# Softmax attention: the first head pair's q and k are loaded group by group inside the projection, and a piece is loaded by eight DMAs in place of ten

## The chip, the cores and the metric

One core of one Trainium2 chip runs the whole program. The metric is the device time of one execution in microseconds (us). A core has five engines that run their own instruction streams and meet at semaphores: TensorE (PE, matrix products; PEld is its weight load), VectorE (DVE), ScalarE (ACT), GpSimd (POOL) and SyncE (SP), which here issues nearly all DMAs. The DMAs themselves are carried by 16 DMA engines.

## The reference, cut to what matters

The program is a chain of six stages over 4096 tokens of 256 features (mixture of experts, linear attention, experts, spiking FFN, softmax attention, spiking FFN). The change touches only the softmax attention:

```python
def _L1_attn_ref(h, Wqvk, Wo):
    B, S, D, H = (2, 512, 256, 16)
    HD = D // H
    ...
    qvk = (h @ Wqvk).reshape(b, s, 3, H, HD)
    q, v, k = (qvk[:, :, 0], qvk[:, :, 1], qvk[:, :, 2])
    scores = jnp.einsum('bshi,bthi->bsth', q, k)
    mask = jnp.where(jnp.arange(s)[None, :] > jnp.arange(s)[:, None], jnp.float32(-jnp.inf), jnp.float32(0.0))
    scores = scores + mask[None, :, :, None]
    scores = scores / math.sqrt(d)
    weights = jax.nn.softmax(scores, axis=2)
    wv = jnp.einsum('bsth,bthi->bshi', weights, v).reshape(b, s, d)
    return wv @ Wo
```

Here it runs on one sequence of 4096 tokens, with 16 heads of 16 features, causal, in float32.

## The kernel before

`stage_softmax_attention` has three parts, each in a scope of its own that ends in a clearing of its semaphores and a barrier of all engines.

**`softmax_project`** (names `soft4p_...`, L1455 on) goes over the tokens in G = 8 groups of 512. For each group PE computes four blocks j of q and k features (L1525) into PSUM, ACT copies a block's high part into `parts[j]` (L1562), DVE the rest (L1616, semaphore `part2`), and SP stores both (512 KB) to the DRAM tensor `qk_parts` (L1490, semaphore `stored[j]`). ACT may write `parts[j]` of the next group only when `stored[j]` says that the last store of it has landed (L1561). So there are 32 stores. After its four q and k blocks, a group has four products for v. The layer norm in front of it has one small `pow` on POOL for each group (L1501).

**`softmax_heads`** (names `soft4h_...`, L1697 on) works on heads in 8 pairs. For a pair, `qs[k]` and `ks[k]` (k alternates between two buffers) hold for each of the two heads h a block of partitions that starts at 64h: 16 rows of q's high part, again 16 of the high part, 16 of the rest (`qs`), and 16 of k's high part, 16 of the rest, 16 of the high part (`ks`). `load` fetches a pair in PIECES = 8 pieces of 512 tokens; a piece takes ten DMAs, five for each head: three of 16 rows x 2 KB into `qs` (L1826), one of 32 rows into `ks` (L1828) and one of 16 rows into `ks` (L1829). SP loads pair 0 before anything else, and each later pair during the pair ahead of it. Rows of ones in `ks` from partition 64h + 32 on are set once by POOL (L1864, four memsets) before any load, since the load overwrites some of them.

PE first waits for two small mask tiles, made by ACT from DMAs (L1818, L2060), and for a tile of zeros (L1868); it writes zeros to `op` with one product (L2027), waits for the whole first pair, and then runs the first maxima:

```python
            pe.wait_ge(const_done, 3)
            pe.matmul(op[:, :], zeros[:, 0:P], zeros[:, 0:HN], start=True, stop=True).then_inc(m["op_zeroed"], 1)
            pe.wait_ge(qk_in[0], LOAD)
            for n, item in first_places():
                item_of(0, 0, (0, *item), n, n % A_RING)
```

`first_places` gives the first 40 score tiles of pair 0 (token groups 0 to 3), whose row maxima DVE takes (L2114), and four "turn" items, in which POOL splits the maxima (L1883, L1886), PE turns them (L1961), DVE copies them out (L2124) and SP sends them into `qs` (L1836). Then the steady program runs: scores (L1997), exponentials on ACT (L2072), values (L2021), while maxima of later tiles and of the next pair fill PE's gaps. POOL builds v of a pair with its column of ones (`take_v`, L1875) ahead of its first use.

**`softmax_output`** (names `soft4o_...`) is the last product.

## Time and profile before

| | us |
|---|---|
| median of three runs | 3585.96 |
| lowest and highest of them | 3576.43, 3588.81 |
| the profiled execution, its own time | 3579.29 |
| its span (first to last instruction) | 3577.6 |
| PE busy | 3223.1 (90%) |
| DVE busy | 2411.9 (67%) |
| ACT busy | 2067.1 (58%) |
| POOL busy | 1074.3 (30%) |

The busy shares are averages over six stages. The change concerns the stretch between the end of the projection and the first maxima of the softmax heads, from about 1580 us to 1757 us after the span's start, and to a small degree the loads of the later pairs.

### The profile page before, as it was taken

To read this page: it belongs to the slowest core of one execution; us is meant where nothing else is said; L and a number is where in the kernel's file an instruction comes from. 1 tells how busy PE (TensorE), PEld (TensorE's weight loads), DVE (VectorE), ACT (ScalarE), POOL (GpSimd) and SP (SyncE) were. 2 spreads that over 40 slices of the span, in tenths; PEclk is the share of its full clock that TensorE was granted. 3 is DMA by queue.
4 is the path that set the end of the run, shared out by engine and by line. 5 is a ranking of instruction groups with operands and counts; after the bars stand their busy time and mean duration, and the time that the engine had idled before them with its cause. 6 is when DMAs were issued, how large, how long until landed. Compare 5 with 4: busy or idle time off the path is not lost. (4 is left out here: it accounts for less than half of the span.)

```text
span 3577.6 us, 70894 instructions
## 1 busy us (share of the span) xinstructions
PE 3223.1 (90%) x25849; PEld 2112.4 (59%) x25849; DVE 2411.9 (67%) x3594; ACT 2067.1 (58%) x4119; POOL 1074.3 (30%) x1155
## 2 busy tenths in 40 slices
PE   4999969996999968874699999999999999999897
PEld 3899969994889957764233333333333333333787
DVE  6343456556433439982688888888787888884499
ACT  2355522222345546642277777777687777778575
POOL 1666643311656557522010101010101111110254
PEclk8999989997999979987599999999899999999998
DMA  5355420000255521024010101000000101000000
GB/s 206 115 177 171 159 62 25 27 4 13 88 168 175 175 94 42 15 81 145 18 29 6 28 6 29 11 24 15 16 24 11 28 7 33 2 2 2 27 19 30
DMA packets 122444, 206.71 MB, mean 58 GB/s; under 512 B 18544, under 2 KB 75888, under 8 KB 122096
## 3 DMA queue, kind: packets, MB, share of 16 engines
q1 hardware_dynamic: 109808, 168.53, 15.0%
q0 software_dynamic: 12288, 33.57, 2.9%
q8 instruction: 215, 3.52, 0.4%
q14 instruction: 133, 1.09, 0.1%
HBM read 127.58 MB, written 73.92 MB: 56 GB/s over the span
## 5 line engine op out<-in xcount | busy, mean ns | idle before, releaser
L2114 DVE TENSOR_REDUCE soft4h_top<-soft4h_ap 128x2 f32<-128x1024 f32 (+3 forms) x1152 | 1257.5, 1132 | 269.7 <-PE soft4h_ap L1935 180.8
L2072 ACT ACTIVATE soft4h_p<-soft4h_st 128x512 f32<-128x512 f32 (+3 forms) x2304 | 1175.4, 560 | 358.2 <-PE soft4h_st L1997 304.4
L1997 PE MATMUL soft4h_st<-soft4h_qs,soft4h_ks 50*128 50x512 f32 (+3 forms) x2304 | 788.0, 444 | 3.3 <-issue 3.3
L1935 PE MATMUL soft4h_ap<-soft4h_ks,soft4h_qs 48*128 48x512 f32 (+3 forms) x2304 | 711.8, 446 | 71.3 <-DMA soft4h_ks<-soft_qk_parts 41.5
L2021 PE MATMUL soft4h_op<-soft4h_p,soft4h_vh 128*17 128x256 f32 (+1 forms) x8704 | 713.9, 382 | 8.4 <-ACT soft4h_op_sb L2082 8.1
L1997 PEld LDWEIGHTS soft4h_st<-soft4h_qs,soft4h_ks 50*128 50x128 f32 x2304 | 338.1, 187 | 491.0 <-ACT soft4h_p L2072 393.6
L547 DVE TENSOR_TENSOR experts_h<-experts_h 128x512 fp32r<-128x512 f32 x248 | 211.9, 868 | 399.4 <-ACT experts_h L521 399.4
L1935 PEld LDWEIGHTS soft4h_ap<-soft4h_ks,soft4h_qs 48*128 48x128 f32 x2304 | 313.3, 190 | 143.9 <-DVE soft4h_top L2114 90.3
L468 PE MATMUL experts_yp<-moe_first,experts_h 128*128 128x256 f32 x1984 | 366.1, 283 | 0.0
L2021 PEld LDWEIGHTS soft4h_op<-soft4h_p,soft4h_vh 128*17 128x17 f32 x8704 | 151.8, 95 | 315.1 <-ACT soft4h_p L2072 152.7
L468 PEld LDWEIGHTS experts_yp<-moe_first,experts_h 128*128 128x128 f32 x1984 | 309.4, 188 | 0.7
L1902 POOL TENSOR_SCALAR_AFFINE_SELECT soft4h_p<-soft4h_p 128x256 f32<-128x256 f32 x256 | 103.7, 406 | 614.9 <-ACT soft4h_p L2072 614.4
L468 PE MATMUL experts_yp<-moe_second,experts_h 128*128 128x256 f32 x992 | 278.2, 280 | 0.0
L520 ACT ACTIVATE experts_h<-experts_hp 128x512 f32<-128x512 f32 x248 | 148.2, 598 | 187.9 <-PE experts_hp L461 187.9
L711 PE MATMUL spikes_yp<-spike_first,spikes_h 128*128 128x256 f32 x1024 | 217.4, 293 | 10.3 <-POOL spikes_h L837 10.3
L837 POOL TENSOR_TENSOR spikes_h<-spikes_h 128x512 fp32r<-128x512 f32 (+1 forms) x144 | 177.7, 1235 | 153.5 <-ACT spikes_h L769 142.9
L461 PE MATMUL experts_hp<-experts_xb,moe_first 128*128 128x512 f32 x736 | 202.2, 396 | 4.1 <-DVE experts_xb L552 4.1
L1883 POOL TENSOR_TENSOR soft4h_neg_parts<-soft4h_neg,soft4h_zero 128x8 fp32r<-128x8 f32 x64 | 12.7, 198 | 603.8 <-DVE soft4h_neg L2118 603.8
L468 PEld LDWEIGHTS experts_yp<-moe_second,experts_h 128*128 128x128 f32 x992 | 187.1, 189 | 0.7
L697 PE MATMUL spikes_bank<-spike_xT,spike_first 128*128 128x512 f32 (+1 forms) x576 | 154.9, 393 | 32.8 <-DVE spike_xT L895 32.7
L711 PEld LDWEIGHTS spikes_yp<-spike_first,spikes_h 128*128 128x128 f32 x1024 | 173.8, 196 | 15.3 <-POOL spikes_h L837 7.9
L429 POOL DMA_INDIRECT slots_x<-moe_xn,core_slot x128 | 126.9, 991 | 147.6 <-POOLq L31 109.2
(246 smaller groups left out, 4946.5 us busy)
## 6 DMA issues: line engine op xcount, KB each, us to landing
moe_raw<-in_up SPq DMA_DIRECT2D x48, 512.0 KB, 5.2
moe_raw<-in_dn SPq DMA_DIRECT2D x48, 512.0 KB, 3.7
experts_xr<-slots_x SPq DMA_DIRECT2D x46, 512.0 KB, 4.6
slots_y<-moe_xn SPq DMA_DIRECT2D x46, 512.0 KB
soft_qk_parts<-soft4p_parts SPq DMA_DIRECT2D x32, 512.0 KB, 2.8
soft4h_qs<-soft_qk_parts SPq DMA_DIRECT2D x384, 32.0 KB
slots_x<-route_blank SPq DMA_DIRECT2D x23, 512.0 KB, 15.0
soft4h_ks<-soft_qk_parts SPq DMA_DIRECT2D x128, 64.0 KB
```

Source lines behind the costliest of these rows:

```text
L461: mm = pe.matmul(hp[f][:, :], w[:, c * F + f * P:c * F + (f + 1) * P], v[c], start=(k == 0), stop=(k == 5))
L468: mm = pe.matmul(yp[t // 2][:, t % 2, :], a[:, f, t * P:(t + 1) * P], b[:, f * D:(f + 1) * D], start=(f == 0 and k == 0), stop=(f == FT - ...
L520: act.activation(h[:, f, :], hp[f][:, :], ACT.Silu)
L547: dve.tensor_tensor(h2[:, f, :], h[:, f, :], h1[:, f, :].bitcast(F32), ALU.subtract).then_inc(h_split, 1)
L697: mm = pe.matmul(bank_of(("up", n))[:, 0:tiles * P], w[:, at:at + P], v[:, c, cols], start=(k == 0), stop=(k == 5))
L711: mm = pe.matmul(yp[g % 2][:, t, :], a[:, f % HT, t * P:(t + 1) * P], b[:, f * D:(f + 1) * D], start=(f == 0 and k == 0 and t % 2 == 0), s ...
L837: pool.tensor_tensor(h2[:, n % HT, 0:cols], h[:, n % HT, 0:cols], h1[:, n % HT, 0:cols].bitcast(F32), ALU.subtract).then_inc(h_split, 1)
L1935: return pe.matmul(ap[slot][:, h, 0:width], qs[k][b:b + KA, t * P:(t + 1) * P], ks[k][b:b + KA, c * N:c * N + width], start=True, stop=c ! ...
L1997: pe.matmul(bank[h][:, lo:N], ks[k][b:b + KS, kt * P:(kt + 1) * P], qs[k][b:b + KS, g * N + lo:(g + 1) * N], start=True, stop=True).then_i ...
L2021: mm = pe.matmul(op[strip:strip + M, lo:HN], vh[k][:, kt, h, :], p[i % P_RING][:, h, qh * HN + lo:(qh + 1) * HN], start=(kt == 0), stop=(i ...
L2072: act.activation(p[i % P_RING][:, h, lo:N], st[(2 * i + h) % ST_RING][:, lo:N], ACT.Exp, scale=SCALE).then_inc(m["exp_done"], 1)
L2114: dve.reduce_max(top[g % 2][:, :, t % TG, c:c + 1], ap[slot][:, :, 0:width], AX_X).then_inc(m["a_free"], 1)
```

## The change

The q and k buffers, the masks, the zeros and a new semaphore `first_in` are allocated outside both parts and handed to both (`shared`). In the projection SP sets out the two mask DMAs right after the weights', POOL sets the four blocks of ones after its third to sixth `pow` and the zeros at the end, and ACT converts the masks after its first four copies of transposed tiles. After the four stores of group g (from g = 1 on) SP waits until the stores of group g - 1 have landed, and loads piece g - 1 of pair 0. The heads part loads only piece 7, and PE waits at its start for pieces 0 to 6 and for piece 7 only ahead of the first tile of token group 7. `load_pair`, used for every pair, fetches the second and third block of `qs` with one DMA of 32 rows, so that a piece takes eight DMAs, four for each head. The stage's own scope now holds a semaphore, so it ends in a clearing and a barrier; the constants of counting follow.

```diff
+def load_pair(sp, qk_parts, qs, ks, HD, pair, cols, sem):
+
+    for h in range(2):
+        rows = bass.ds((pair * 2 + h) * HD, HD)
+        b = 64 * h
+        sp.dma_start(qs[b:b + HD, cols].bitcast(F32), qk_parts[0, 0, rows, cols]).then_inc(sem, 16)
+        sp.dma_start(qs[b + HD:b + 3 * HD, cols].bitcast(F32), qk_parts[0, 0:2, rows, cols]).then_inc(sem, 16)
+        sp.dma_start(ks[b:b + 2 * HD, cols].bitcast(F32), qk_parts[1, 0:2, rows, cols]).then_inc(sem, 16)
+        sp.dma_start(ks[b + 2 * HD:b + 3 * HD, cols].bitcast(F32), qk_parts[1, 0, rows, cols]).then_inc(sem, 16)
+
+PAIR_DMAS = 8
...
@@ def softmax_project
         def _(sp):
             sp.dma_start(w_raw[:, :, :], ins["swqvk"].rearrange("p (c n) -> p c n", c=DC)).then_inc(w_in, 16)
+            for n, name in enumerate(("hide_qk2", "ident2")):
+                sp.dma_start(shared["mask_raw"][:, n, :, :], ins[name]).then_inc(mask_in, 16)
             for g in range(G):
                 for j in range(4):
                     sp.wait_ge(m["part2"], g * 4 + (j + 1))
                     dst = qk_parts[j // 2, :, (j % 2) * P:(j % 2 + 1) * P, g * N:(g + 1) * N]
                     sp.dma_start(dst.rearrange("a p n -> p a n"), parts[j][:, :, :].bitcast(F32)).then_inc(stored[j], 16)
+                if g == 1:
+                    sp.wait_ge(ones_set, 2)
+                if g:
+                    for j in range(4):
+                        sp.wait_ge(stored[j], 16 * g)
+                    load_pair(sp, qk_parts, qs[0], ks[0], HD, 0, slice((g - 1) * N, g * N), shared["first_in"])
             for j in range(4):
                 sp.wait_ge(stored[j], 16 * G)
...
                 pool.tensor_tensor(ln["rstd"][:, at], var[:, at], half_neg[:, :], ALU.pow).then_inc(rstd_done, 1)
+                if 2 <= q < 6:
+                    k, h = divmod(q - 2, 2)
+                    b = 64 * h + 2 * HD
+                    pool.wait_ge(rstd_done, q + 1)
+                    pool.memset(ks[k][b:b + 32, :].bitcast(F32), 1.0).then_inc(ones_set, 1)
+                    pool.wait_ge(ones_set, q - 1)
+            pool.memset(shared["zeros"][:, :], 0.0).then_inc(const_done, 1)
...
             for t in range(TT):
                 turned_out(t)
+            act.wait_ge(mask_in, 32)
+            for n, dst in enumerate(("hide_qk", "ident")):
+                act.activation(shared[dst][:, :, :], shared["mask_raw"][:, n, :, :], ACT.Copy).then_inc(const_done, 1)
...
@@ def softmax_heads
-            sp.wait_ge(ones_set, 4)
-            for piece in range(PIECES):
-                load(0, 0, piece)
+            load(0, 0, PIECES - 1)
...
-                for h in range(2):
-                    b = 64 * h + 2 * HD
-                    pool.memset(ks[k][b:b + 32, :].bitcast(F32), 1.0).then_inc(ones_set, 1)
-                    pool.wait_ge(ones_set, 2 * k + h + 1)
                 pool.memset(vh[k][:, :, :, HD:M], 1.0).then_inc(m["vh_ready"], 1)
                 pool.wait_ge(m["vh_ready"], k + 1)
-            pool.memset(zeros[:, :], 0.0).then_inc(const_done, 1)
...
-            pe.wait_ge(const_done, 3)
             pe.matmul(op[:, :], zeros[:, 0:P], zeros[:, 0:HN], start=True, stop=True).then_inc(m["op_zeroed"], 1)
-            pe.wait_ge(qk_in[0], LOAD)
+            pe.wait_ge(first_in, LOAD - PIECE)
...
+                    if not waited and any(last_piece(item) for item in items):
+                        waited = True
+                        pe.wait_ge(qk_in[0], PIECE)
```

How this stands in the instruction streams: on SP, in the kernel before, between the projection's weights (L1485) and the first pair's loads, where `soft4h_qs` and `soft4h_ks` are the pair's buffers and `x3` or `x32` says how many instructions of one kind follow each other:

```order
L1485 DMA soft4p_w_raw<-in_swqvk 128x1536
L1490 DMA soft_qk_parts<-soft4p_parts 128x2x512 x32
L1461 UNCONDITIONAL_BRANCH
L1815 UNCONDITIONAL_BRANCH
L1818 DMA soft4h_mask_raw<-in_hide_qk 128x256
L1818 DMA soft4h_mask_raw<-in_ident 128x256
L1826 DMA soft4h_qs<-soft_qk_parts 16x512 x3
L1828 DMA soft4h_ks<-soft_qk_parts 32x1x512
L1829 DMA soft4h_ks<-soft_qk_parts 16x512
```

and the same place of the changed kernel, from the weights to the stores of group 2 (its names are `soft_qs` and `soft_ks`, its stores L1511):

```order
L1504 DMA soft4p_w_raw<-in_swqvk 128x1536
L1506 DMA soft_mask_raw<-in_hide_qk 128x256
L1506 DMA soft_mask_raw<-in_ident 128x256
L1511 DMA soft_qk_parts<-soft4p_parts 128x2x512 x8
L1442 DMA soft_qs<-soft_qk_parts 16x512
L1443 DMA soft_qs<-soft_qk_parts 32x1x512
L1444 DMA soft_ks<-soft_qk_parts 32x1x512
L1445 DMA soft_ks<-soft_qk_parts 16x512
L1442 DMA soft_qs<-soft_qk_parts 16x512
...
L1511 DMA soft_qk_parts<-soft4p_parts 128x2x512 x4
```

The 32 stores, which stood together, are now 8, and then six times 4, with eight loads between them; seven pieces stand ahead of the end of the projection, two DMAs of a head's four have 32 rows, and the masks stand ahead of all stores.

On POOL, at the start of the heads part of the kernel before (the four `soft4h_ks` memsets are the ones), the last of the two rounds and what follows it:

```order
L1864 MEMSET soft4h_ks 32x4096 x2
L1866 MEMSET soft4h_vh 128x64
L1868 MEMSET soft4h_zeros 128x512
L1869 MEMSET soft4h_zero 128x1
L1875 TENSOR_TENSOR soft4h_vh<-soft4v_v,soft4h_zero 128x64x16
```

and in the changed kernel, from the projection's third `pow` to the same place of the heads:

```order
L1528 TENSOR_TENSOR soft4p_ln_rstd<-soft4p_ln_var,soft4p_half_neg 128x4 x3
L1533 MEMSET soft_ks 32x4096
L1528 TENSOR_TENSOR soft4p_ln_rstd<-soft4p_ln_var,soft4p_half_neg 128x4
L1533 MEMSET soft_ks 32x4096
...
L1535 MEMSET soft_zeros 128x512
L1479 UNCONDITIONAL_BRANCH
L30 ISA
L1884 UNCONDITIONAL_BRANCH
L1887 MEMSET soft4h_vh 128x64 x2
L1889 MEMSET soft4h_zero 128x1
L1895 TENSOR_TENSOR soft4h_vh<-soft_v,soft4h_zero 128x64x16
```

The four memsets of ones moved between the `pow`s of the projection and the zeros to its end; at the start of the heads two short memsets of `vh` and one of a column are left ahead of `take_v`.

## Rows read from the trace of the kernel before

**Rows 1.** Windows by stage: busy us of each engine, TensorE clock, DMA share, GB/s

```profile
1580.00:1650.00 70.00, 70.00 (x419) 60.77 (x418) 49.24 (x139) 37.10 (x87) 5.62 (x6) 1.00 0.61 227
1660.00:1711.00 51.00, 0.39 (x1) 0.10 (x1) 0.00 (x0) 0.00 (x0) 10.94 (x8) 0.50 0.27 62
1711.00:1757.00 46.00, 31.39 (x149) 14.76 (x150) 40.58 (x46) 0.00 (x0) 1.20 (x6) 0.50 0.00 1
```

**Rows 2.** Timeline of PE: start, duration, line, operation, [idle before, releaser]

```profile
1576.15 2.90 PE L1525 MATMUL soft4p_qp<-soft4p_xT,soft4p_w 128*128 128x512 f32 x6 [1.02 <-DVE soft4p_xT L1598]
...
1636.93 1.64 PE L1525 MATMUL soft4p_qp<-soft4p_xT,soft4p_w 128*128 128x512 f32 x6
...
1648.58 3.04 PE L1538 MATMUL soft4p_vp<-soft4p_w,soft4p_xT 128*128 128x256 f32 x24
1669.36 0.39 PE L2027 MATMUL soft4h_op<-soft4h_zeros 128*128 128x256 bf16 x1 [17.73 <-POOL soft4h_zeros L1868]
1711.26 0.47 PE L1935 MATMUL soft4h_ap<-soft4h_ks,soft4h_qs 48*128 48x128 f32 x2 [41.51 <-DMA soft4h_ks<-soft_qk_parts]
```

**Rows 3.** Timeline of SP's DMA issues, same stretch

```profile
1636.74 13.76 SPq L1490 DMA_DIRECT2D soft_qk_parts<-soft4p_parts  x8
...
1668.47 1.27 SPq L1826 DMA_DIRECT2D soft4h_qs<-soft_qk_parts  x3
...
1706.29 1.35 SPq L1826 DMA_DIRECT2D soft4h_qs<-soft_qk_parts  x3
1707.67 0.62 SPq L1828 DMA_DIRECT2D soft4h_ks<-soft_qk_parts  x1
1708.34 0.41 SPq L1829 DMA_DIRECT2D soft4h_ks<-soft_qk_parts  x1
1717.74 42.66 SPq L1836 DMA_DIRECT2D soft4h_qs<-soft4h_neg_rows  x7
```

**Rows 4.** Timeline of POOL at the start of the heads

```profile
1653.99 7.07 POOL L1864 MEMSET soft4h_ks<- 32x4096 f32 x2 [27.16 <-POOLq L31]
...
1668.77 0.53 POOL L1868 MEMSET soft4h_zeros<- 128x512 bf16 x1
...
1669.60 1.89 POOL L1875 TENSOR_TENSOR soft4h_vh<-soft4v_v,soft4h_zero 128x1024 f32<-128x1024 f32 x1 [0.26 <-POOL soft4h_zero L1869]
```

**Rows 5.** Timeline of DVE: a group's first and last part, and the next group's first

```profile
1594.17 0.69 DVE L1616 TENSOR_TENSOR soft4p_parts<-soft4p_qp,soft4p_parts 128x512 fp32r<-128x512 f32 x1 [0.26 <-ACT soft4p_parts L1562]
...
1626.69 0.69 DVE L1616 TENSOR_TENSOR soft4p_parts<-soft4p_qp,soft4p_parts 128x512 fp32r<-128x512 f32 x1 [0.95 <-ACT soft4p_parts L1562]
...
1636.02 0.69 DVE L1616 TENSOR_TENSOR soft4p_parts<-soft4p_qp,soft4p_parts 128x512 fp32r<-128x512 f32 x1 [3.15 <-ACT soft4p_parts L1562]
```

**Rows 6.** Windows: length, TensorE clock, mean busy share of 16 DMA engines, GB/s

```profile
1597.00:1597.25 0.25, 1.00 0.66 246
1597.25:1597.50 0.25, 1.00 0.07 25
1648.00:1652.00 4.00, 1.00 1.02 378
1668.50:1711.00 42.50, 0.50 0.32 74
1710.50:1711.00 0.50, 0.50 0.06 21
1768.00:1769.50 1.50, 0.50 0.30 66
1773.75:1774.00 0.25, 0.50 0.13 49
```

**Rows 7.** Timeline of ACT around the projection's first block

```profile
1579.09 0.60 ACT L1562 ACTIVATE soft4p_parts<-soft4p_qp 128x512 fp32r<-128x512 f32 x1 [3.54 <-PE soft4p_qp L1525]
```

**Rows 8.** Timeline of POOL and SP at the heads' end and the output's start

```profile
3306.41 0.40 POOL L1894 TENSOR_TENSOR soft_o_all<-soft4h_og,soft4h_rden 128x128 f32<-128x128 f32 x1 [2.02 <-DVE soft4h_og L2137]
3307.66 0.36 SPq L2178 DMA_DIRECT2D soft4o_wo<-in_swo  x1
```

More of the change, by code:

```diff
@@ L1445, in stage_softmax_attention, with softmax_project @@
         s = Scope(nc, ctx, stage)
-        o_all = s.sb("o_all", [P, T, H, HD])
-        with ExitStack() as mid:
-            sv = Scope(nc, mid, f"{stage}v")
-            v = sv.sb("v", [P, T, H, HD])
-            softmax_project(nc, core, f"{stage}p", ins, qk_parts, v, H, HD)
-            softmax_heads(nc, core, f"{stage}h", ins, qk_parts, v, o_all, H, HD)
+        v = s.sb("v", [P, T, H, HD])
+        shared = dict(qs=[s.sb(f"qs{k}", [P, Tok], F32R) for k in range(2)],
+                      ks=[s.sb(f"ks{k}", [P, Tok], F32R) for k in range(2)],
+                      mask_raw=s.sb("mask_raw", [P, 2, 2, P]), hide_qk=s.sb("hide_qk", [P, 2, P], BF16),
+                      ident=s.sb("identb", [P, 2, P], BF16), zeros=s.sb("zeros", [P, 4 * P], BF16),
+                      first_in=s.sem("first_in"))
+        softmax_project(nc, core, f"{stage}p", ins, qk_parts, v, shared, H, HD)
+        o_all = s.sb("o_all", [P, T, H, HD])
+        softmax_heads(nc, core, f"{stage}h", ins, qk_parts, v, shared, o_all, H, HD)
         softmax_output(nc, core, f"{stage}o", ins, o_all, H, HD)
-def softmax_project(nc, core, stage, ins, qk_parts, v, H, HD):
+def softmax_project(nc, core, stage, ins, qk_parts, v, shared, H, HD):
     T, x = core["T"], core["x"]
+    qs, ks = shared["qs"], shared["ks"]
     TT = 4
@@ L1694, in heads_plan, with softmax_heads @@
     return steps, [i[1:] for items in at for i in items if i[0] == 1], at, ends
-def softmax_heads(nc, core, stage, ins, qk_parts, v, o_all, H, HD):
+def softmax_heads(nc, core, stage, ins, qk_parts, v, shared, o_all, H, HD):
     T = core["T"]
@@ L1729, in ends_group, with last_piece @@
         return item[1] == "max" and item[2] % TG == TG - 1 and item[3] == item[2] // TG
+    def last_piece(item):
+        return item[0] == 0 and item[1] == "max" and item[2] // TG == G - 1
     DONE = (-1, "out", G - 1, 0)
@@ L1772, in softmax_heads @@
         s = Scope(nc, ctx, stage)
-        qs = [s.sb(f"qs{k}", [P, Tok], F32R) for k in range(2)]
-        ks = [s.sb(f"ks{k}", [P, Tok], F32R) for k in range(2)]
+        qs, ks, first_in = shared["qs"], shared["ks"], shared["first_in"]
+        hide_qk, ident, zeros = shared["hide_qk"], shared["ident"], shared["zeros"]
         vh = [s.sb(f"vh{k}", [P, T, 2, M]) for k in range(2)]
@@ L1816, in _ @@
         def _(sp):
-            for n, name in enumerate(("hide_qk2", "ident2")):
-                sp.dma_start(mask_raw[:, n, :, :], ins[name]).then_inc(mask_in, 16)
             def load(pair, k, piece):
-                cols = slice(piece * N, (piece + 1) * N)
-                for h in range(2):
-                    rows = bass.ds((pair * 2 + h) * HD, HD)
-                    b = 64 * h
-                    for n, part in enumerate((0, 0, 1)):
-                        sp.dma_start(qs[k][b + n * HD:b + (n + 1) * HD, cols].bitcast(F32), qk_parts[0, part, rows, cols]).then_inc(qk_in[k], 16)
-                    src = qk_parts[1, 0:2, rows, cols]
-                    sp.dma_start(ks[k][b:b + 2 * HD, cols].bitcast(F32), src).then_inc(qk_in[k], 16)
-                    sp.dma_start(ks[k][b + 2 * HD:b + 3 * HD, cols].bitcast(F32), qk_parts[1, 0, rows, cols]).then_inc(qk_in[k], 16)
+                load_pair(sp, qk_parts, qs[k], ks[k], HD, pair, slice(piece * N, (piece + 1) * N), qk_in[k])
             def maxima(pair, k, g, place):
@@ L1861, in _ @@
             for k in range(2):
-                for h in range(2):
-                    b = 64 * h + 2 * HD
-                    pool.memset(ks[k][b:b + 32, :].bitcast(F32), 1.0).then_inc(ones_set, 1)
-                    pool.wait_ge(ones_set, 2 * k + h + 1)
                 pool.memset(vh[k][:, :, :, HD:M], 1.0).then_inc(m["vh_ready"], 1)
                 pool.wait_ge(m["vh_ready"], k + 1)
-            pool.memset(zeros[:, :], 0.0).then_inc(const_done, 1)
             pool.memset(zero[:, :], 0.0).then_inc(zero_set, 1)
@@ L2032, in body @@
             def body(pair, k, half, has_prev, has_next):
-                entered = False
+                entered, waited = False, has_prev
                 for i in range(NS):
                     items = here(at[i], has_prev, has_next)
+                    if not waited and any(last_piece(item) for item in items):
+                        waited = True
+                        pe.wait_ge(qk_in[0], PIECE)
                     if not entered and any(item[0] > 0 for item in items):
                         entered = True
-                        pe.wait_ge(qk_in[1 - k], (half + 1 + k) * LOAD)
+                        pe.wait_ge(qk_in[1 - k], (half + 1) * LOAD + k * PIECE)
                     placed = [(item, ring_base(pair) + places[has_prev, has_next][item],
@@ L2057, in _ @@
         def _(act):
-            act.wait_ge(mask_in, 32)
-            for n, dst in enumerate((hide_qk, ident)):
-                act.activation(dst[:, :, :], mask_raw[:, n, :, :], ACT.Copy).then_inc(const_done, 1)
             act.sem_inc(m["exp_done"], 3)
```

10 lines of the change are left out of this document (4 added, 6 removed).

## The prediction, on record before the changed kernel was run

> **What bounds the kernel now.** I read the windows by stage first, then the timelines of PE, SP and POOL at the seam between projection and heads. In the windows the projection keeps PE busy for 70.00 of 70 us at full clock; then PE does 0.39 us of work in 51 us; then the first maxima run with DVE busy for 40.58 of 46 us [rows 1]. So the seam is nearly pure waiting. PE's last product of the projection ends at 1651.62, its first of the heads starts at 1711.26, and what released it is the DMA of the first pair: 59.6 us of idling for want of one load [rows 2]. SP and POOL say what that load waited for. The heads' first instruction is at 1653.99, 2.4 us after PE stopped (last store, barrier). POOL then sets the ones and the small columns, and only at 1668.47, 14.5 us later, does SP start the loads [rows 3, 4]. It issues 80 DMAs until 1708.34 + 0.41 = 1708.75, which is 40.3 us, or 0.50 us a DMA, and PE is released 2.5 us after the last one [rows 2, 3]. This seam is in series with everything after it, so what is taken out of it comes off the end.
>
> **The change part by part.**
>
> *The seam, if only issue time counts.* The ones (14.5 us) go to the projection: four memsets of 3.5 us, 14 us in all, beside a POOL that is busy for 5.6 of 70 us and a DVE that idles for 20.8 of them [rows 1, 4]. Each comes right after a `pow`, and the next `pow` is due a group later, 9.3 us (1626.69 to 1636.02) [rows 5], so none is late. No row shows DVE beside a memset; at worst it would wait out all 14 us, which its idle 20.8 us hold: 0. The first two memsets are done long before SP asks for them at the end of group 1. The masks cost ACT two copies of about 0.4 us in a gap of 3.54 us ahead of the first block [rows 7]: 0; without that gap it would be 0.8 us once. Zeros move too, 0.5 us at the end of POOL's list, before anyone needs them. In the heads POOL keeps three short memsets and `take_v` of 1.89 us [rows 4], over some 3 us after the start, and PE's start comes later than the heads' start by more than that (below): 0.
>
> Of the loads, 56 DMAs go to the projection and 8 are left for the heads. SP's last store there ends its issue at 1650.50 (1636.74 + 13.76) [rows 3]. Behind it now stand the eight DMAs of piece 6: 4 of 16 rows at 0.45 us (a third of 1.35) and 4 of 32 rows at 0.67 with the gap behind them, 4.5 us, until 1655.0 [rows 3]. With 2.5 us to land, PE starts at 1657.5 instead of 1711.26: 53.8 us saved. During the other groups 4.5 us of issue fits between a group's last store and the next group's first (9.3 us less three steps of 1.6, about 4.5 us) [rows 2, 5]. Piece 7's 4.5 us of issue end before SP's first send of maxima, which came 6.5 us after PE's start (1717.74) [rows 2, 3].
>
> *What the DMA engines make of it.* This is the step that decides the size. In the loads of the next pair the traffic of the last 32-row DMA stands alone: the windows there show 0.13 of 16 engines busy at 49 GB/s [rows 6]. 0.13 of 16 is two engines, 24.5 GB/s each. So a 32-row load of 65.5 KB is carried by two engines, for 65.5 / 49 = 1.34 us. A 16-row load is spread: three of them (98 KB) fill the window from 1768.00, at 0.30 of 1.5 us, 0.15 us of each engine for one [rows 6]. Stores are spread as well: at 378 GB/s, with all engines busy, one of 524 KB takes 1.39 us of every engine [rows 6].
>
> The new q DMA has the form of the 32-row k DMA on both sides, so I put it on the same two engines. The Trainium skill, page "DMA: Bandwidth & Descriptors", section "Why a DMA increments its semaphore by 16 and not by 1", has a rule that speaks against this merging: a DMA uses the largest number of engines up to 16 that divides the outermost dimension of both sides, and always the lowest-numbered ones. For 2 parts on one side and 32 rows on the other that is two engines, always the same two; an even spread would give 1657.5 as above, the rule gives the backlog below. The trace agrees for the k load (0.13 busy); no row shows the merged q load.
>
> On those two engines a piece now costs 4 x 1.34 + 4 x 0.15 = 5.96 us (before, 2 x 1.34 + 8 x 0.15 = 3.9), and a group's four stores 4 x 1.39 = 5.56. Together 11.5 us are asked in each group of 9.3 us [rows 5]. The stores of the next group queue behind the loads, so their landing falls behind by 2.2 us a group, first within the slack of `stored`, then in ACT's wait at L1561, which stands ahead of all of ACT's other work in the projection, and so of PE. From there the two engines set the pace. Group 1's last part is ready at 1594.86 and its stores are off the engines at 1597.3 [rows 5, 6]. From then they have seven pieces and six groups of stores without a gap: 7 x 5.96 + 6 x 5.56 = 75.1 us, until 1672.4. The last bytes before were moved until about 1710.75, half a microsecond ahead of PE's start [rows 2, 6]; so PE starts at 1672.9. The heads are entered before that: the last store is off the engines 6 us earlier, at 1666.4, and landing and barrier take 2.1 us (1653.99 less 1650.50, less the 1.39 of the transfer) [rows 3, 4]; so the 4.5 us of piece 7 and POOL's 3 us are hidden still. Saved: 1711.26 - 1672.9 = 38.4 us.
>
> *What is added.* One clearing and barrier at the stage's end. The nearest rows hold two such steps and a start, from 3306.81 to 3307.66, 0.85 us [rows 8]; below it is 0, I take 0.4. The new wait for piece 7 comes long after it has landed: 0. In the steady part SP issues 16 DMAs fewer per pair, and the two engines work 5.96 us in place of 3.9 for each piece; both are off the path, as sends of maxima have tens of microseconds ahead of their use: 0.
>
> *The clock.* It was at 0.50 for all of the first maxima [rows 1]. PE is idle for longer than 2.4 us in any case before the heads, and I take the same low clock after. Were it full there, DVE's busy time would be the bound and 46 - 40.6 = 5.4 us more would go.
>
> *Sum.* 38.4 - 0.4 = 38.0 us less. Against the profiled execution's own 3579.3 that is 3541.3; against the median 3586.0, which lies 6.7 above it, 3548.0. I predict between the two, 3545.
>
> **Rivals.**
>
> *A. The seam shrinks by the full 53.4 us (53.8 - 0.4).* For it: the k load is seen on two engines only in one lone stretch; if the merged q load were spread over 16 (0.3 us in place of 1.34), a piece would cost 3.9 us, with stores 9.4 us in a group of 9.3, no backlog to speak of. Against: its form is that of the k load. It gives 3579.3 - 53.4 = 3525.9, up to 3532.6 from the median.
>
> *B. The backlog is deeper.* Over the whole first load the busy engines moved 74 / (0.32 x 16) = 14.5 GB/s each [rows 6], at which a 32-row load takes 2.27 us. A piece costs 9.7 us, PE starts at 1597.3 + 67.8 + 33.4 + 0.5 = 1699.0, and 12 us are saved: 3567 to 3574. Against: the lone rows show 24.5 GB/s, and the average includes short DMAs that mostly wait.
>
> *C. The clock falls inside the projection.* ACT's waits leave PE some 2 us idle in each later group. At low clock six products took 2.90 us against 1.64 [rows 2], so four groups of 9.3 would stretch by 0.77 x 37.3 = 28.7 us. The backlog dissolves, and PE starts at 1657.5 + 28.7 = 1686.2: 25 us saved, 3555 to 3561.
>
> *D. Slower.* The loads' rows on the two engines are served worse still beside stores. PE starts where it did when 7 pieces cost 1711.26 - 0.5 - 1597.3 - 33.4 = 80 us, that is at 2.7 us for a 32-row load, twice its lone price. At 3.3 us (13.8 a piece) the start is at 1727.8, 17 us later than before: 3596 to 3603. For it: ACT's wait makes every store's delay the projection's. Against: nothing in the rows shows more than 2.27 us.
>
> **How the numbers follow.** Forecast 0.60; A 0.22; B 0.07; C 0.07; D 0.04. The forecast alone, with 1.34 to 1.5 us for a 32-row load and 0.15 to 0.2 for a 16-row one and either base, spans 3535 to 3556. The range reaches from A with a base at the runs' lower end (3576 - 53 = 3523) to C and the edge of B, 3565. About 0.3% (10.8 us) is what a measurement of this kernel can tell from no change. The forecast, A, C and most of B are beyond it: faster 0.93; the rest of B and the near part of D: same 0.04; slower 0.03.
>
> **What the changed profile would show.** PE's first product of the heads some 38 us earlier (A: 54, B: 12), with a DMA of `soft_ks` or `soft_qs` as releaser. Stores of groups 4 to 7 landing later after their issue than those of group 1, ACT waiting for a DMA ahead of its L1562-like copies for about 2 us a group from group 4 or 5 on, and windows in the projection that hold 0.13 of the DMA engines busy at about 49 GB/s after each burst. In A the projection keeps its 9.3 us a group and ACT waits for PE alone. All later stages should only be shifted. The prediction is wrong if the projection isn't longer, if the merged load uses more engines, or if a stage behind the seam changes its length by more than some microseconds.

## The result, and the profile after

| | before | after |
|---|---|---|
| median of 6 runs each | 3585.5 us (3576.4 to 3598.4) | 3553.5 us (3539.9 to 3559.8) |
| the profiled execution: time, span | 3579.3, 3577.6 us | 3553.6, 3551.9 us |
| its mean granted TensorE clock | 0.943 | 0.945 |
| projection's first load (`w_raw`) issued | 1566.05 | 1564.16 |
| PE's first maxima product | 1711.26 | 1672.12 |
| last `o_all` of the heads written | 3306.81 | 3281.02 |

The ratio of the times, after to before, is 0.9907, with a 95% interval of 0.9881 to 0.9933. The medians lie 32 us apart, and the forecast was 3545 us. The table gives the account between the two profiled executions. From the projection's first load to the first maxima product ("the seam" below) it took 145.21 us before and takes 107.96 after, 37.25 less. From there to the last `o_all` ("the heads") it took 1595.55 and takes 1608.90, 13.35 more. What lies ahead of the projection is 1.89 shorter, what lies behind the heads 0.1 longer. The sum is 25.7, the difference of the spans. So the seam gave about what was forecast, and a stage that was to be only shifted gave back a third of it, in this execution.

PE's timeline of the kernel after, from the projection's last product on, answers to [rows 2]:

```profile
1656.73 1.70 PE L1572 MATMUL soft4p_vp<-soft4p_w,soft4p_xT 128*128 128x256 f32 x12 [1.89 <-ACT soft_v L1605]
1667.38 0.37 PE L2046 MATMUL soft4h_op<-soft_zeros 128*128 128x256 bf16 x1 [8.96 <-PEq L31]
1672.12 0.47 PE L1955 MATMUL soft4h_ap<-soft_ks,soft_qs 48*128 48x128 f32 x2 [4.36 <-DMA soft_ks<-soft_qk_parts]
```

PE's gap of 59.6 us is now 13.7 (1658.43 to 1672.12), and its last 4.36 us still wait for a DMA of `soft_ks`. Windows of the kernel after, all engines (PE, PEld, DVE, ACT, POOL), then clock, DMA share and GB/s, answer to [rows 1, 6]:

```profile
1590.00:1652.00 62.00, 57.83 (x342) 49.20 (x341) 46.87 (x111) 29.65 (x71) 14.90 (x8) 1.00 0.68 235
1672.00:1718.00 46.00, 31.51 (x149) 14.87 (x150) 40.72 (x46) 0.00 (x0) 1.20 (x6) 0.50 0.02 7
1718.00:1787.00 69.00, 68.13 (x390) 24.52 (x389) 38.77 (x44) 33.93 (x70) 6.88 (x19) 0.51 0.07 18
1663.00:1664.00 1.00, 0.00 (x0) 0.00 (x0) 0.00 (x0) 0.00 (x0) 0.00 (x0) 0.58 0.13 51
1666.00:1667.00 1.00, 0.00 (x0) 0.00 (x0) 0.00 (x0) 0.00 (x0) 0.00 (x0) 0.50 0.13 51
```

Three things are to be seen. PE is busy for 57.8 of 62 us in the projection, where it was busy without a gap before. While PE idles ahead of the heads, 0.13 of the DMA engines move 51 GB/s: the lone picture of a 32-row load. And behind the first maxima, which take 46 us at clock 0.50 as before, another 69 us pass at 0.51 with PE busy for 68 of them.

The tile view of `soft4p_parts` gives the stores' issues and ACT's waits in the projection:

```profile
L1511 SPq DMA_DIRECT2D soft_qk_parts<-soft4p_parts x32: 372/395/772, 1578.8 to 1657.2; - x32
  PE soft4p_qp L1559: 21.5, 24
  DMA soft_qk_parts<-soft4p_parts: 9.4, 8
DMA to landing us min/median/max: 2.7/5.7/9.3
```

ACT sat 9.4 us in 8 waits for a store, where it had none before; a store lands up to 9.3 us after its issue. The eight waits stand in ACT's timeline in the last two groups only, the first of each group being the long one:

```profile
1641.24 0.60 ACT L1599 ACTIVATE soft4p_parts<-soft4p_qp 128x512 fp32r<-128x512 f32 x1 [2.58 <-DMA soft_qk_parts<-soft4p_parts]
1642.48 0.60 ACT L1599 ACTIVATE soft4p_parts<-soft4p_qp 128x512 fp32r<-128x512 f32 x1 [0.37 <-DMA soft_qk_parts<-soft4p_parts]
...
1651.92 0.60 ACT L1599 ACTIVATE soft4p_parts<-soft4p_qp 128x512 fp32r<-128x512 f32 x1 [3.56 <-DMA soft_qk_parts<-soft4p_parts]
1653.16 0.60 ACT L1599 ACTIVATE soft4p_parts<-soft4p_qp 128x512 fp32r<-128x512 f32 x1 [0.65 <-DMA soft_qk_parts<-soft4p_parts]
```

What the forecast put at nothing stands in two timelines of the same moment. DVE (the second row is the stalled one, the last its ordinary length):

```profile
1589.70 0.41 DVE L1635 TENSOR_TENSOR soft4p_xT<-soft4p_trp,soft4p_xT 128x256 fp32r<-128x256 f32 x1
1590.03 3.49 DVE L99 TENSOR_SCALAR soft4p_xn<-core_x,soft4p_ln_mean,soft4p_ln_rstd 128x256 f32<-128x256 f32 x1
1593.43 0.67 DVE L1653 TENSOR_TENSOR soft4p_parts<-soft4p_qp,soft4p_parts 128x512 fp32r<-128x512 f32 x1
1594.03 0.41 DVE L1635 TENSOR_TENSOR soft4p_xT<-soft4p_trp,soft4p_xT 128x256 fp32r<-128x256 f32 x1
1594.36 0.40 DVE L99 TENSOR_SCALAR soft4p_xn<-core_x,soft4p_ln_mean,soft4p_ln_rstd 128x256 f32<-128x256 f32 x1
```

and POOL:

```profile
1588.77 1.01 POOL L1528 TENSOR_TENSOR soft4p_ln_rstd<-soft4p_ln_var,soft4p_half_neg 128x4 f32<-128x4 f32 x1 [6.26 <-DVE soft4p_ln_var L1624]
1589.85 3.52 POOL L1533 MEMSET soft_ks<- 32x4096 f32 x1
1599.62 1.01 POOL L1528 TENSOR_TENSOR soft4p_ln_rstd<-soft4p_ln_var,soft4p_half_neg 128x4 f32<-128x4 f32 x1 [6.26 <-DVE soft4p_ln_var L1624]
```

The memset of ones runs from 1589.85 to 1593.37. DVE's normalise at L99, of 0.40 us, starts inside it and ends at 1593.52, just behind it. The two `pow`s around the memset stand 10.85 us apart, where a group took 9.33 [rows 5]. PE waits for `xT` for 1.3 us, once in each of the four groups that hold a memset; before, it had no such wait in the projection.

### The profile page after: what moved, and what is told of

The parts are those of the page before. It is cut to its first block and busy times, and to the rows that moved or that the text cites. A ratio compares the mean times of both kernels' runs of the same rounds, so it can differ in the third digit from the quotient of the medians.

```text
span 3551.9 us, 70670 instructions
## 1 busy us (share of the span) xinstructions
PE 3235.3 (91%) x25849; PEld 2111.8 (59%) x25849; DVE 2427.8 (68%) x3594; ACT 2067.1 (58%) x4119; POOL 1076.1 (30%) x1155
## 5 line engine op out<-in xcount | busy, mean ns | idle before, releaser
L2017 PE MATMUL soft4h_st<-soft_qs,soft_ks 50*128 50x512 f32 (+3 forms) x2304 | 794.2, 447 | 3.3 <-issue 3.3
L1955 PE MATMUL soft4h_ap<-soft_ks,soft_qs 48*128 48x512 f32 (+3 forms) x2304 | 719.6, 449 | 33.8 <-DVE soft4h_top L2133 15.8
L2017 PEld LDWEIGHTS soft4h_st<-soft_qs,soft_ks 50*128 50x128 f32 x2304 | 340.0, 188 | 496.9 <-ACT soft4h_p L2091 397.6
L1955 PEld LDWEIGHTS soft4h_ap<-soft_ks,soft_qs 48*128 48x128 f32 x2304 | 316.7, 192 | 105.8 <-DVE soft4h_top L2133 89.3
L1922 POOL TENSOR_SCALAR_AFFINE_SELECT soft4h_p<-soft4h_p 128x256 f32<-128x256 f32 x256 | 103.7, 406 | 622.4 <-ACT soft4h_p L2091 621.9
```

Of the source, the lines that this page charges most:

```text
L1955: return pe.matmul(ap[slot][:, h, 0:width], qs[k][b:b + KA, t * P:(t + 1) * P], ks[k][b:b + KA, c * N:c * N + width], start=True, stop=c ! ...
L2017: pe.matmul(bank[h][:, lo:N], ks[k][b:b + KS, kt * P:(kt + 1) * P], qs[k][b:b + KS, g * N + lo:(g + 1) * N], start=True, stop=True).then_i ...
```

## The experiments

Unless it says otherwise, a kernel is the changed one with the edit shown. A ratio is to the kernel before, run beside it, with its 95% interval. Seam, heads and low time are those of the one profiled execution of each kernel, and the median is over all its runs. "Low time" is how long the heads, from their first scores product on, ran at clock 0.50, added up from windows of 10 us as (1 - clock) / 0.5 x 10.

### e1 and e2: ten and twelve DMAs to a piece

If two engines carry the piece, unmerging the q load, and then the k load too, should take the traffic off them. The rival is SP, which issues more.

```diff
-        sp.dma_start(qs[b + HD:b + 3 * HD, cols].bitcast(F32), qk_parts[0, 0:2, rows, cols]).then_inc(sem, 16)
+        sp.dma_start(qs[b + HD:b + 2 * HD, cols].bitcast(F32), qk_parts[0, 0, rows, cols]).then_inc(sem, 16)
+        sp.dma_start(qs[b + 2 * HD:b + 3 * HD, cols].bitcast(F32), qk_parts[0, 1, rows, cols]).then_inc(sem, 16)
...
-PAIR_DMAS = 8
+PAIR_DMAS = 10
```

and in e2 the k load of 32 rows is cut in the same way, with `PAIR_DMAS = 12`.

> The changed kernel with ten DMAs for each piece again (the merged q load split into its two 16-row loads). Theory (two DMA engines carry each 32-row load, and set the pace of the projection): a piece costs those two 3.9 us in place of 5.96, with 5.56 for stores 9.4 us a group, so the backlog goes. ACT no longer waits for stores, and PE's first maxima start about 98 us after the projection's start instead of 108.0, although SP issues two DMAs more. Rival (the two engines were not what the seam waited for, SP's issue or the group length was): 108 us or more, since a piece takes SP 0.5 us longer.

> The changed kernel with twelve 16-row DMAs for each piece: no load is carried by two engines alone. Theory: windows with 0.13 of the DMA engines busy at 49 GB/s disappear, stores land 2.8 us after their issue in all groups, PE's first maxima start about 97 us after the projection's start (108.0 in the changed kernel), because the last landing is shorter by up to 1 us than with 32-row loads and the issue longer by 0.9 us a piece than with eight. Rival (many small DMAs make SP late for the stores): the groups stretch to more than 10.9 us and the start stays at 105 or more.

Measured: e1 3539.6 us (ratio 0.9887, 0.9851 to 0.9923), seam 103.7, heads 1599.9, low time 52. e2 3540.1 us (0.9882, 0.9859 to 0.9906), seam 106.3, heads 1593.5, low time 36. SP's issues in e2, from one group's stores to the next's:

```profile
1629.39 3.16 SPq L1513 DMA_DIRECT2D soft_qk_parts<-soft4p_parts  x4
1632.71 1.11 SPq L1442 DMA_DIRECT2D soft_qs<-soft_qk_parts  x1
1633.86 1.21 SPq L1443 DMA_DIRECT2D soft_qs<-soft_qk_parts  x1
1635.11 0.44 SPq L1444 DMA_DIRECT2D soft_qs<-soft_qk_parts  x1
...
1639.30 0.42 SPq L1447 DMA_DIRECT2D soft_ks<-soft_qk_parts  x1
1639.77 3.14 SPq L1513 DMA_DIRECT2D soft_qk_parts<-soft4p_parts  x4
1643.07 1.12 SPq L1442 DMA_DIRECT2D soft_qs<-soft_qk_parts  x1
```

The queue has no gap left: from stores to stores it takes 10.38 us (1629.39 to 1639.77), against a group of 9.33. Twelve loads take 7.0 us here, because the first two, right behind the stores, last 1.1 to 1.2 us each and not 0.42; in e1 ten take 5.8 to 6.7. The stores are now issued late, by up to 7 us after DVE has written the part (e2, group 6; 4.3 in e1), and ACT waits again (9.3 us, 8 times, in e2; 3.9 us, 4 times, in e1), though stores in e2 land 2.8 to 5.7 us after their issue (2.8 was expected). The seam shrank by 4.2 and 1.7 us, not by the 10 to 11 expected. So the two-engine backlog was a bound, and right below it lies another, SP's issue. The expectations failed in size. The rival of e2, SP late for the stores and a start at 105 us or more, came true; e1 lies between its two.

### e3: the ones in pieces of 512 columns

```diff
-                    pool.memset(ks[k][b:b + 32, :].bitcast(F32), 1.0).then_inc(ones_set, 1)
-                    pool.wait_ge(ones_set, q - 1)
+                    for c in range(8):
+                        pool.memset(ks[k][b:b + 32, c * 512:(c + 1) * 512].bitcast(F32), 1.0).then_inc(ones_set, 1)
+                    pool.wait_ge(ones_set, 8 * (q - 1))
```

and SP waits for 16 counts in place of 2.

> The changed kernel with each memset of ones (32x4096, 3.52 us) cut into eight of 32x512, at the same places. Theory (a running POOL memset holds up DVE's normalise from SBUF to SBUF for as long as that one instruction runs: 3.49 us in place of 0.40): the longest L99-form instruction is under 1.2 us, groups 0 to 3 take 9.3 to 9.8 us in place of 10.85, the first piece is loaded some 3 us earlier, and PE's first maxima start 104 to 105 us after the projection's start (108.0), since the two DMA engines still set the pace from there. Rival (POOL keeps DVE out for the whole row of memsets, or what delays DVE is the pow): still 3.5 us and 108.

Measured: 3550.4 us (0.9912, 0.9889 to 0.9935); in its profile the seam is 104.36 and the heads 1592.7, low time 35. The tile view of `soft4p_xn` (minimum, median, maximum in ns), and DVE's timeline beside the second memset, which runs from 1590.04 to 1594.12:

```profile
L99 DVE TENSOR_SCALAR soft4p_xn<-core_x,soft4p_ln_mean,soft4p_ln_rstd x32: 400/406/779, 1570.7 to 1633.9; 128x256 f32<-128x256 f32 x32
```

```profile
1590.70 0.47 DVE L99 TENSOR_SCALAR soft4p_xn<-core_x,soft4p_ln_mean,soft4p_ln_rstd 128x256 f32<-128x256 f32 x1
1592.31 0.41 DVE L99 TENSOR_SCALAR soft4p_xn<-core_x,soft4p_ln_mean,soft4p_ln_rstd 128x256 f32<-128x256 f32 x1
```

The longest L99 is 0.78 us, where the whole memset made it up to 3.66, and the seam is as expected. A memset holds this DVE instruction until its own end, and short ones hold it shortly. The seam is 3.6 us shorter. It isn't the full 6.0 of four groups, since two memsets stand ahead of the first piece and the other two behind it, where the DMA engines have the pace already: ACT waits 17.0 us for stores, in 14 waits, and stores land up to 10.0 us late. The median didn't follow the seam, which the section on e9 and e10 explains.

### e4: PE kept busy through the gap

The forecast took the low clock in the first maxima as given by PE's idling before them. Here PE multiplies zeros in the gap: 40 products at the projection's end, 20 at the heads' start.

```diff
+            pe.wait_ge(m["part2"], 4 * G)
+            pe.wait_ge(const_done, 3)
+            for n in range(40):
+                pe.matmul(qp[n % 4][:, :], shared["zeros"][:, 0:P], shared["zeros"][:, :], start=True, stop=True)
...
+            for n in range(20):
+                pe.matmul(ap[n % A_RING][:, 0, :], zeros[:, 0:P], zeros[:, :], start=True, stop=True)
```

> The changed kernel with 40 products of zeros on PE at the end of the projection and 20 more ahead of the wait for the first pair, about 9 and 4 us of work in time in which PE idles. Theory (the clock at 0.50 in the first maxima and for 66 us of full work behind them is what lengthened the heads from 1595.6 to 1608.9 us, and it follows from PE's idle time at the seam): the clock stays at 1.00 through the first maxima, these take 41 to 43 us in place of 46, the stretch behind them is never at 0.50, and the heads from the first maxima to their end take 1570 to 1585 us. Rival (in the first maxima PE is busy too little for the full clock anyway): the clock falls inside them, they take 46 us, and the heads' length stays between 1595 and 1610.

Measured: 3552.4 us (0.9917, 0.9886 to 0.9949), seam 108.6, heads 1601.9, low time 61. Windows of PE, clock, DMA share, GB/s:

```profile
1660.00:1670.00 10.00, 9.32 (x46) 1.00 0.37 125
1670.00:1680.00 10.00, 7.61 (x53) 0.94 0.23 58
1677.00:1678.00 1.00, 0.50 (x2) 1.00 0.14 51
1679.00:1680.00 1.00, 0.17 (x1) 0.50 0.03 10
1680.00:1720.00 40.00, 26.80 (x117) 0.50 0.00 1
1720.00:1764.00 44.00, 43.13 (x243) 0.50 0.07 19
```

The clock was full when the first maxima began at 1674.76 and fell inside them, some 4 us later: PE is busy for 26.8 of 40 us there, waiting for DVE. So in this run the low clock of the phase doesn't come from the gap ahead of it, and filling the gap didn't give it back. The theory fell, and the rival holds: the maxima took 44.7 us in place of 45.4.

### e5: the changed kernel once more

> The changed kernel itself, once more. Theory (the 13.3 us by which the heads took longer than before, 1608.9 against 1595.6, are the clock of this one execution and not the change): the time from the projection's start to the first maxima is 108 us again within 0.5, and the heads from there to their end take another length, the shorter the sooner the clock is back at 1.00; with some 15 to 20 us at 0.50 behind the first scores it is 1593 to 1600. Rival (the change lengthens the heads): 1607 to 1611 again.

One run: 3541.3 us, seam 108.13, heads 1591.9, low time 31; its projection waits are the same to 0.4 us. Windows behind the first scores product:

```profile
1723.00:1743.00 20.00, 19.12 (x103) 0.50 0.08 21
1743.00:1753.00 10.00, 9.86 (x90) 1.00 0.04 10
```

The same code that stayed at 0.50 for 69 us with PE busy stayed there for 20 us here. The seam repeats within 0.2 us, the heads differ by 17 us. They came out even shorter than the 1593 to 1600 expected.

### e6: the merged load alone, in the kernel before

```diff
-                    for n, part in enumerate((0, 0, 1)):
-                        sp.dma_start(qs[k][b + n * HD:b + (n + 1) * HD, cols].bitcast(F32), qk_parts[0, part, rows, cols]).then_inc(qk_in[k], 16)
+                    sp.dma_start(qs[k][b:b + HD, cols].bitcast(F32), qk_parts[0, 0, rows, cols]).then_inc(qk_in[k], 16)
+                    sp.dma_start(qs[k][b + HD:b + 3 * HD, cols].bitcast(F32), qk_parts[0, 0:2, rows, cols]).then_inc(qk_in[k], 16)
```

with 8 DMAs to a piece in the count that `LOAD` waits for.

> The kernel before with only the second and third block of q loaded by one DMA of 32 rows (eight DMAs a piece), nothing moved. Theory (two DMA engines carry all 32-row loads): the first pair's loads take the two engines 8 x 5.96 = 47.7 us, more than SP's issue, and PE starts about 50 us after SP's first load (42.8 before): the merge alone makes the seam 7 us longer. Rival (the price of a load is SP's issue): 64 DMAs in 36 us and PE's start 38.5 us after the first load.

One run: 3609.3 us. SP's first issue of the load, the windows while its tail lands, and PE's release:

```profile
1665.37 0.34 SPq L1825 DMA_DIRECT2D soft4h_qs<-soft_qk_parts  x1
```

```profile
1708.00:1712.00 4.00, 0.00 (x0) 0.00 (x0) 0.00 (x0) 0.00 (x0) 0.00 (x0) 0.50 0.13 49
1712.00:1713.00 1.00, 0.00 (x0) 0.00 (x0) 0.00 (x0) 0.00 (x0) 0.00 (x0) 0.50 0.13 49
```

```profile
1715.18 0.47 PE L1935 MATMUL soft4h_ap<-soft4h_ks,soft4h_qs 48*128 48x128 f32 x2 [48.53 <-DMA soft4h_ks<-soft_qk_parts]
```

From the first issue to PE's start it takes 49.8 us; before it took 42.8 (1668.47 to 1711.26). SP issued 16 DMAs fewer and was done at 1706.0, and then 0.13 of the engines worked off a queue alone for 9 us. The forecast's prices give it: 32 loads of 1.34 us and 32 of 0.15 are 47.7. So the merging of DMAs by itself costs 7 us where the load stands in series. The rest of this run's excess goes with the clock: low time 116 us, heads 1620.7, mean clock 0.935.

### e7: eight DMAs, but with rows interleaved

`ks` and `qs` hold 48 rows to a head: part 0, part 1 or 0 again. Here each merged DMA has the 16 rows as its outermost dimension and the two parts inside. The doubled q rows are read twice by one DMA.

```diff
-        sp.dma_start(qs[b:b + HD, cols].bitcast(F32), qk_parts[0, 0, rows, cols]).then_inc(sem, 16)
-        sp.dma_start(qs[b + HD:b + 3 * HD, cols].bitcast(F32), qk_parts[0, 0:2, rows, cols]).then_inc(sem, 16)
-        sp.dma_start(ks[b:b + 2 * HD, cols].bitcast(F32), qk_parts[1, 0:2, rows, cols]).then_inc(sem, 16)
+        n = cols.stop - cols.start
+        twice = qk_parts[0, 0, rows, cols].unsqueeze(1).broadcast_to([HD, 2, n])
+        sp.dma_start(qs[b:b + 2 * HD, cols].bitcast(F32), twice).then_inc(sem, 16)
+        sp.dma_start(qs[b + 2 * HD:b + 3 * HD, cols].bitcast(F32), qk_parts[0, 1, rows, cols]).then_inc(sem, 16)
+        sp.dma_start(ks[b:b + 2 * HD, cols].bitcast(F32), qk_parts[1, 0:2, rows, cols].rearrange("a r n -> r a n")).then_inc(sem, 16)
```

The order of the contracted rows changes with this: q is laid out as (part 0, part 0) row by row and k as (part 0, part 1) row by row, so the products that are summed are the same three in another order.

> The changed kernel with eight DMAs a piece, but rows laid so that each 32-row load has 16 rows as its outermost dimension on the DRAM side: q's high part twice and k's high part and rest stand alternately in the buffers (the sum over rows is the same), and the rest of q and the third block of k are 16-row loads. Theory (the number of engines follows from the outer dimension of both sides, and with 16 there is neither the backlog of two engines nor a tenth DMA for SP): no window at 0.13 and 49 GB/s, ACT waits for stores under 2 us in all, and PE's first maxima start 98 to 100 us after the projection's start. Rival (SP's issue, longer while stores are under way, binds as in the runs with ten and twelve DMAs): 102 us or more. If the loads are still on two engines: 108.

Measured: 3532.2 us (3529.0 to 3541.8), ratio 0.9836 (0.9783 to 0.989). The seam is 101.18, heads 1602.5, low time 61. PE at the seam:

```profile
1654.76 3.04 PE L1574 MATMUL soft4p_vp<-soft4p_w,soft4p_xT 128*128 128x256 f32 x24
1667.09 0.37 PE L2048 MATMUL soft4h_op<-soft_zeros 128*128 128x256 bf16 x1 [9.30 <-PEq L31]
1667.40 0.47 PE L1957 MATMUL soft4h_ap<-soft_ks,soft_qs 48*128 48x128 f32 x2
```

and SP's issues of piece 6 (eight DMAs, two of them shown last) and the first of piece 7:

```profile
1656.41 3.15 SPq L1513 DMA_DIRECT2D soft_qk_parts<-soft4p_parts  x4
1659.73 1.13 SPq L1444 DMA_DIRECT2D soft_qs<-soft_qk_parts  x1
1660.90 1.31 SPq L1445 DMA_DIRECT2D soft_qs<-soft_qk_parts  x1
...
1664.71 0.56 SPq L1446 DMA_DIRECT2D soft_ks<-soft_qk_parts  x1
1665.32 0.58 SPq L1447 DMA_DIRECT2D soft_ks<-soft_qk_parts  x1
1667.06 0.57 SPq L1444 DMA_DIRECT2D soft_qs<-soft_qk_parts  x1
```

No DMA releases PE any more, ACT has no wait for a store, and stores land within 5.6 us. What is left of the seam is the four memsets (the projection, from its first load to PE's last product, takes 91.6 us and took 85.6) and SP: it issues group 7's four stores 2.0 to 4.2 us after DVE has written the parts, and its last eight issues, which take 6.2 us, end at 1665.90, 1.2 us ahead of the heads' first one. The expected 98 to 100 was missed by 1.2, the rival's 102 and more by 0.8; the direct signs (releaser, waits, landing) show that the backlog is gone. That SP binds next, as the rival says, its late stores show as well.

### e8: both, interleaved rows and ones in pieces

The edits of e7 and e3 together.

> The same with the memsets of ones in pieces of 32x512 as well. Theory: groups of the projection take 9.3 to 9.8 us each, and the first maxima start 93 to 95 us after its start; the whole is 51 us shorter at the seam than the kernel before. Rival (without the memsets' delay SP has less time a group and binds): 98 or more.

Measured: 3533.5 us (3531.3 to 3571.1), ratio 0.9874 (0.9797 to 0.9952). The seam is 95.60, 0.6 above what was expected; heads 1597.5, low time 47. The projection takes 87.6 us to PE's last product, 4.0 less than in e7, of the 6.0 that the memsets cost. The other 2 us are mostly this execution's start: its first block comes 0.6 us later after the first load than e10's, the same code once more, and the clock comes back later. Here are PE, clock, DMA share and GB/s, first of e8, then of e10:

```profile
1582.00:1586.50 4.50, 4.50 (x15) 0.50 0.18 68
```

```profile
1582.00:1584.50 2.50, 2.50 (x8) 0.51 0.02 7
1584.50:1590.00 5.50, 5.50 (x32) 1.00 0.54 206
```

Counted from the first load, the clock came back after 17 us in e8 and after 13 to 14 in e10 and all other profiles. The second block's six products took 2.91 us in e8 and 1.81 in e10. And e10's projection takes 85.86 us, against 85.58 in the kernel before. So the ones in pieces cost nearly nothing there.

### e9 and e10: the kernel before, and e8, once more

> The kernel before once more, one look. Theory (the length of the heads at low clock is decided anew in each execution, whatever the kernel): the seam from the projection's first load to PE's first maxima product is again 145.2 us within 0.5, while the heads (first maxima to POOL's last o_all, 1595.6 us in the profile before) come out elsewhere in 1592 to 1625, with a time at clock 0.50 behind the first scores product that is not 17 us, and the run's time follows its mean clock by about 30 us for each 0.01. Rival (the heads of the kernel before are always short, and the change made them longer): the heads within 3 us of 1595.6.

> The version with interleaved rows and the ones in pieces of 512 columns once more, with five rounds, for its interval. Seam 95.6 us within 0.7 as in its first look. Theory (the seam is 49.6 us shorter than before's 145.2, the rest only scatters with the clock): median 3528 to 3540, ratio to before 0.984 to 0.988, below the changed kernel's 0.9907. Rival (its 3571 in the first look is its rule, not a draw of the clock): median over 3545.

e9, one run: 3588.8 us, seam 145.90 (0.2 outside what was expected), heads 1597.9, low time 51. The heads thus came within 3 us of the profile before, which was the rival's number: this run doesn't show what it was made for. But the eleven other runs of the kernel before beside it go from 3579.8 us at clock 0.942 to 3608.2 at 0.934. e10: 3549.0 us (3530.5 to 3556.6) beside a before of 3592.9, ratio 0.9862 (0.9832 to 0.9892), inside the ratio expected; the median is above the 3540 expected and above the rival's 3545, where the kernel before, run beside it, is 7.3 us above its own earlier 3585.5, so the ratio is the fairer test. Its seam is 94.39, 1.2 below e8's, where 0.7 was expected; the projection's start, shown above, gives that. Its windows:

```profile
1711.00:1801.00 90.00, 89.13 (x504) 0.50 0.07 19
1801.00:1811.00 10.00, 9.96 (x72) 0.73 0.08 22
```

Here PE was busy for 89 of 90 us and stayed at 0.50; in e8, the same code, it was back at full clock 26 us after the first scores product. The heads took 1619.1 and 1597.5.

All twelve profiles put in order of the low time:

| profile | low time, us | heads, us |
|---|---|---|
| e5 (the changed kernel) | 30.6 | 1591.9 |
| e3 | 34.8 | 1592.7 |
| e2 | 36.0 | 1593.5 |
| before | 44.8 | 1595.6 |
| e8 | 46.6 | 1597.5 |
| e9 (the kernel before) | 51.2 | 1597.9 |
| e1 | 52.4 | 1599.9 |
| e4 | 61.2 | 1601.9 |
| e7 | 61.4 | 1602.5 |
| after | 75.4 | 1608.9 |
| e10 (as e8) | 102.6 | 1619.1 |
| e6 (before, merged load) | 116.0 | 1620.7 |

A straight line through them, 1580.3 + 0.362 x low time, misses none by over 1.7 us. The same code stands far apart in it twice (e5 and after, e8 and e10).

## Why the prediction was right, and where it was not

**The backlog on two engines: right.** The step "PE starts at 1672.9" met 1672.12, with the releaser, the lone windows at 0.13 (in the projection too, as from 1641 to 1642) and the late landings that it named. From 1600 to 1668 no window of 1 us falls below 0.13, so nothing speaks against two engines that work without a gap. The test of its core is e6 (the merged load costs 7 us by itself, as 1.34 us on two engines gives) and e7 (spread over the engines it costs no wait at all). The rule that the forecast quoted from the Trainium skill, page "DMA: Bandwidth & Descriptors", section "Why a DMA increments its semaphore by 16 and not by 1", agrees with these runs: with two parts outermost two engines moved 49 to 51 GB/s, and with sixteen rows outermost the backlog was gone. Of rival A the premise was wrong as stated. In kernels that meet it, with all loads spread, its 53.4 us are nearly reached, but only with the ones in pieces as well: the seam is 44.0 us shorter in e7 (145.21 to 101.18) and 49.6 and 50.8 in e8 and e10.

**The mis-sized term: the ones.** "No row shows DVE beside a memset; at worst it would wait out all 14 us, which its idle 20.8 us hold: 0." The worst case was nearly the true one, 3.49 us for an instruction of 0.40 and four such, and the step from there to 0 failed. An engine's idle time over 70 us says nothing about a stall of 3.5 us in one piece: DVE's normalise feeds PE's transposes and DVE's `xT` feeds PE's products, so a stalled normalise holds PE up. Each group with a memset took 10.85 us in place of 9.33, 1.5 us more; four groups make 6.0 us of projection, as e7 shows (91.6 against 85.6). In the changed kernel, where the later part is paced by the DMA engines, 3.6 us of it reached the seam (e3). The Trainium skill, page "SBUF — State Buffer", section "Who interferes with whom", has the rule that was passed over: a `tensor_scalar` may run in a mode that takes the port pair which DVE shares with GpSimd, and then whichever of the two comes second is blocked for the whole instruction. The trace agrees in that L99 ended 0.15 us behind the memset; the mode itself no row shows.

**An error the other way hid it.** Counted from the projection's first load, the forecast put the seam at 106.85 us (1672.9 less 1566.05); 107.96 came. With the stall nearly gone the kernel took 104.36 (e3), so the forecast without it was 2.5 us too large, and the two nearly cancelled. What made it too large isn't shown. The close hit on 1672.12 is in part luck.

**SP's issue: too low.** "4.5 us" for a piece's eight DMAs was taken from a queue that carried loads alone. Right behind stores the first loads take up to 1.4 us to issue, and of the changed kernel's pieces 0 to 6 each takes 4.9 to 6.5 us. So SP was late there too, with the first store of groups 2 to 6 by 1.1 to 2.4 us. That the DMA engines were still the tighter bound is read from e1, which loads SP more and has a seam 4.2 us shorter; how much of ACT's waits is SP's isn't separated. In e1, e2 and e7 SP was what bound next.

**ACT's waits: right in kind, wrong in size and place.** Forecast were about 2 us a group from group 4 or 5 on; 3.7 and 5.7 us came, in groups 6 and 7. In e3, whose groups the memsets hardly stretch, the waits do begin in group 4 (1.9, 4.3, 5.2 and 5.6 us), so the place was missed for the same reason as the ones.

**The steps put at nothing: these held.** The next `pow` was not late (POOL sat 6.26 us before each one behind a memset), the masks' copies left PE's first block where it was (10.3 us after the first load, 10.1 before; only e8 stands out, with 11.0), and SP issued piece 7 at 1667.35, ahead of the forecast's heads' start of 1668.5.

**"All later stages should only be shifted": wrong for this execution.** The heads took 13.35 us more, and the prediction itself had named a change of more than some microseconds behind the seam as a sign of being wrong. The line through the twelve profiles gives 11.1 of it to 30.6 us more of low clock. That isn't shown to be the change's doing: the same code drew 31 and 75. Nor did e4 find a lever on it. What decides when the clock comes back, with PE 94 to 99% busy all the while, stays open; so does whether an earlier start shifts the odds. The medians, over six runs each, contain it: 32.0 us faster, against a seam of 37.2 and a forecast of 38.0 in all.

## What to carry to other kernels

- Merging DMAs saves issue time but can cut the engines that carry them. Look at the DMA share of a stretch where the merged one is alone (0.13 of 16 is two engines), and put the larger dimension outermost: the same eight DMAs then cost no wait (seam 101.2 in place of 108.0; with the ones in pieces 94.4 to 95.6). The last has the shortest seam found. Its ratios (0.9862 and 0.9874) and e7's (0.9836) have intervals that overlap that of the changed kernel's 0.9907, so the seam shows the gain and the total only suggests it.
- Work that goes to an idle POOL can hold DVE. Here a memset held a tensor-scalar between SBUF tiles, and no instruction with a PSUM operand. Price it as a stall of its full length at the worst place in the chain, or cut it into short pieces.
- Moving one bound uncovers the next within a few us (two DMA engines, then SP's issue, then the stage's end): compute each one's load per group before trusting the gain.

## What the runs showed of the hardware that was not expected

- A memset on POOL, which reads nothing, held a DVE tensor-scalar between SBUF tiles to the memset's end: 3.47 to 3.66 us for 0.40. Eight short memsets (4.08 us in all) held it for 0.78 at most in e3, 0.90 in e8. Tensor-tensors that read PSUM and SBUF ran beside them at their usual length: 0.69 us for each of eleven writes of `soft4p_parts` in e3, 0.41 for the writes of `soft4p_xT`.
- An issue on SP's queue takes 0.42 us for a load of 16 rows when only loads are under way, and 1.1 to 1.3 us for the first two behind four stores (e2, e7); in the changed kernel up to 1.4.
- With PE busy for 89 of 90 us, the granted clock stayed at 0.50 for all of them in e10, for 69 us after the first scores product in the changed kernel, and for some 20 us in e5. Each us of it cost the heads 0.36 us, which is what the 29 us between the two ends of the table are made of. That the runs without a profile scatter by 20 to 40 us for the same reason is likely, since their times fall as their mean clock rises, but it isn't shown.
